# First batch of an attention block: rstd by pairs of tiles, weights scaled as they are rounded, V tiles in thirds between maxima

## What was changed

- Statistics of the first batch are aggregated for two tiles at a time, POOL makes the rstd of those two columns alone (and no shift, which only later batches use), and DVE normalises a pair after the statistics of the next pair, with the xT_lo of earlier tiles between. The semaphore counts of `rstd_of` for the later batches go down by one.
- ACT rounds the q weights with the factor SCALE in one instruction, where it scaled them in place first and then rounded them. Their lo parts are made by DVE from the unscaled weights with `scalar_tensor_tensor` (raw * SCALE - hi), behind its last xT_lo; POOL made them before. ACT splits a chunk of weights after each pair of tiles.
- The copy of the first batch's statistics and the scaling of the q bias come later in DVE's program.
- The first four V tiles are projected in thirds of four matmuls with one row after each, where three rows stood ahead of each whole tile. The projection of head 1's first half is cut likewise.

```diff
@@ -291,14 +295,21 @@
                 pool.wait_ge(half_set, 3)
                 def rstd_of(b):
-                    pool.wait_ge(bn_done, b + 1)
+                    pool.wait_ge(bn_done, b)
                     pool.tensor_tensor(rstd[:, :], mean_var[:, :, 1], eps[:, :], ALU.add).then_inc(eps_done, 1)
-                    pool.wait_ge(eps_done, b + 1)
+                    pool.wait_ge(eps_done, b)
...
+
+                def first_rstd_of(i):
+                    pair = slice(2 * i, 2 * i + 2)
+                    pool.wait_ge(first_bn, i + 1)
+                    pool.tensor_tensor(rstd[:, pair], mean_var[:, pair, 1], eps[:, pair], ALU.add).then_inc(first_eps, 1)
+                    pool.wait_ge(first_eps, i + 1)
+                    pool.tensor_tensor(rstd[:, pair], rstd[:, pair], neg_half[:, pair], ALU.pow).then_inc(first_scaled, 1)
...
-                rstd_of(0)
+                for i in range(TT // 2):
+                    first_rstd_of(i)
                 for kc in range(KC):
                     pool.wait_ge(wk_hi_done, kc + 1)
                     pool.tensor_tensor(wqk_lo[:, kc, :, 1, :], wqk_raw[:, kc, :, :, 1], f32(wqk_hi[:, kc, :, 1, :]),
                                        ALU.subtract).then_inc(wk_lo_done, 1)
-                for kc in range(KC):
-                    pool.wait_ge(wq_hi_done, kc + 1)
-                    pool.tensor_tensor(wqk_lo[:, kc, :, 0, :], wqk_raw[:, kc, :, :, 0], f32(wqk_hi[:, kc, :, 0, :]),
-                                       ALU.subtract).then_inc(wq_lo_done, 1)
                 pool.wait_ge(wv_hi_done, 1)
                 pool.tensor_tensor(wv_lo[:, :, :], wv_raw, f32(wv_hi[:, :, :]), ALU.subtract).then_inc(wv_lo_done, 1)
...
                 def keep_stats(b):
 
-                    dve.wait_ge(rstd_done, b + 1)
                     dve.tensor_copy(ln1_stats[:, slice(b * TT, b * TT + TT), 0], mean_var[:, :, 0])
                     dve.tensor_copy(ln1_stats[:, slice(b * TT, b * TT + TT), 1], rstd[:, :]).then_inc(stats_kept, 1)
...
-                for t in range(TT):
-                    stats(0, t)
-                dve.wait_ge(bn_step, TT)
-                aggregate()
-                keep_stats(0)
-                for t in range(TT):
+                for i in range(TT // 2):
+                    for t in (2 * i, 2 * i + 1):
+                        stats(0, t)
+                    dve.wait_ge(bn_step, 2 * i + 2)
+                    for t in (2 * i, 2 * i + 1):
+                        ins = dve.bn_aggr(mean_var[:, t, :], bn6[:, t, :])
+                    ins.then_inc(first_bn, 1)
+                    if i >= 1:
+                        for t in (2 * i - 2, 2 * i - 1):
+                            dve.wait_ge(first_scaled, i)
+                            normalise(0, t)
+                    if i >= 2:
+                        for t in (2 * i - 4, 2 * i - 3):
+                            store_xT_lo(0, t, first_turns[t % 4])
+                dve.wait_ge(first_scaled, TT // 2)
+                for t in (TT - 2, TT - 1):
                     normalise(0, t)
-                    if t >= 2:
-                        store_xT_lo(0, t - 2, first_turns[(t - 2) % 4])
+                for t in range(TT - 4, TT):
+                    store_xT_lo(0, t, first_turns[t % 4])
+                for kc in range(KC):
+                    dve.wait_ge(wq_hi_done, kc + 1)
+                    dve.scalar_tensor_tensor(wqk_lo[:, kc, :, 0, :], wqk_raw[:, kc, :, :, 0], SCALE,
+                                             f32(wqk_hi[:, kc, :, 0, :]), ALU.mult, ALU.subtract).then_inc(wq_lo_done, 1)
                 dve.wait_ge(b_in, 48)
                 dve.tensor_scalar(bqk[0:DH, :], bqk[0:DH, :], SCALE, None, ALU.mult).then_inc(bqk_done, 1)
-                for t in (TT - 2, TT - 1):
-                    store_xT_lo(0, t, first_turns[t % 4])
+                keep_stats(0)
                 for half in range(2):
                     store_qk_lo(0, 0, half, (ps_misc, ps_o)[half])
                 for t in range(4):
...
                     act.wait_ge(wqk_in[kc], 16)
                     act.activation(wqk_hi[:, kc, :, 1, :], wqk_raw[:, kc, :, :, 1], ACT.Copy).then_inc(wk_hi_done, 1)
-                    act.activation(wqk_raw[:, kc, :, :, 0], wqk_raw[:, kc, :, :, 0], ACT.Copy,
-                                   scale=SCALE).then_inc(wq_scaled, 1)
-                    act.wait_ge(wq_scaled, kc + 1)
-                    act.activation(wqk_hi[:, kc, :, 0, :], wqk_raw[:, kc, :, :, 0], ACT.Copy).then_inc(wq_hi_done, 1)
+                    act.activation(wqk_hi[:, kc, :, 0, :], wqk_raw[:, kc, :, :, 0], ACT.Copy,
+                                   scale=SCALE).then_inc(wq_hi_done, 1)
...
-                for kc in range(KC - 1):
+                for kc in range(KC):
+                    for t in (2 * kc, 2 * kc + 1):
+                        store_xT_hi(0, t, first_turns[t % 4])
                     split_wqk(kc)
-                for t in range(TT):
-                    store_xT_hi(0, t, first_turns[t % 4])
-                    if t == 1:
-                        split_wqk(KC - 1)
                 act.wait_ge(wv_in, 16)
                 act.activation(wv_hi[:, :, :], wv_raw, ACT.Copy).then_inc(wv_hi_done, 1)
...
-                def project_v(b, t):
+                def project_v(b, t, first=0, end=12):
                     prods = [(xt, w, kc) for kc in range(KC) for xt, w in ((xT_lo, wv_hi), (xT_hi, wv_lo), (xT_hi, wv_hi))]
-                    for i, (xt, w, kc) in enumerate(prods):
+                    for i in range(first, end):
+                        xt, w, kc = prods[i]
                         ins = pe.matmul(v_bank(b, t), xt[:, kc, t * P:(t + 1) * P], w[:, kc, :], start=(i == 0), stop=(i == 11))
-                    ins.then_inc(v_done, 1)
+                    if end == 12:
+                        ins.then_inc(v_done, 1)
...
                 pe.wait_ge(wv_lo_done, 1)
                 pe.wait_ge(ones_set, 3)
                 for t in range(4):
-                    rows(0, 0, 3 * t, 3 * t + 3)
-                    project_v(0, t)
-                rows(0, 0, 12, 14)
+                    for i in range(3):
+                        project_v(0, t, 4 * i, 4 * i + 4)
+                        rows(0, 0, 3 * t + i, 3 * t + i + 1)
                 free_of_qk(0, 0, 0)
-                project_qk(0, 1, 0, 0, 12)
-                rows(0, 0, 14, 16)
+                for i in range(3):
+                    project_qk(0, 1, 0, 4 * i, 4 * i + 4)
+                    rows(0, 0, 12 + i, 13 + i)
+                rows(0, 0, 15, 16)
```

More of the change, by code:

```diff
@@ L125, in attention_pass @@
         bqk_done = sem("bqk_done")
-        wq_scaled = sem("wq_scaled")
         wq_hi_done = sem("wq_hi_done")
@@ L138, in attention_pass @@
         rstd_step = sem("rstd_step")
+        first_bn = sem("first_bn")
+        first_eps = sem("first_eps")
+        first_shift = sem("first_shift")
+        first_rstd = sem("first_rstd")
+        first_scaled = sem("first_scaled")
         shift_step = sem("shift_step")
@@ L293, in rstd_of @@
                 def rstd_of(b):
-                    pool.wait_ge(bn_done, b + 1)
+                    pool.wait_ge(bn_done, b)
                     pool.tensor_tensor(rstd[:, :], mean_var[:, :, 1], eps[:, :], ALU.add).then_inc(eps_done, 1)
-                    pool.wait_ge(eps_done, b + 1)
+                    pool.wait_ge(eps_done, b)
                     pool.tensor_tensor(shift[:, :], mean_var[:, :, 0], neg_one[:, :], ALU.mult).then_inc(shift_step, 1)
                     pool.tensor_tensor(rstd[:, :], rstd[:, :], neg_half[:, :], ALU.pow).then_inc(rstd_step, 1)
-                    pool.wait_ge(shift_step, b + 1)
-                    pool.wait_ge(rstd_step, b + 1)
+                    pool.wait_ge(shift_step, b)
+                    pool.wait_ge(rstd_step, b)
                     pool.tensor_tensor(shift[:, :], shift[:, :], rstd[:, :], ALU.mult).then_inc(rstd_done, 1)
+                def first_rstd_of(i):
[4 more added lines that the diff above has]
+                    pool.tensor_tensor(rstd[:, pair], rstd[:, pair], neg_half[:, pair], ALU.pow).then_inc(first_scaled, 1)
                 def add_probs(b, h, j):
@@ L547, in split_wqk @@
                     act.activation(wqk_hi[:, kc, :, 1, :], wqk_raw[:, kc, :, :, 1], ACT.Copy).then_inc(wk_hi_done, 1)
-                    act.activation(wqk_raw[:, kc, :, :, 0], wqk_raw[:, kc, :, :, 0], ACT.Copy,
-                                   scale=SCALE).then_inc(wq_scaled, 1)
-                    act.wait_ge(wq_scaled, kc + 1)
-                    act.activation(wqk_hi[:, kc, :, 0, :], wqk_raw[:, kc, :, :, 0], ACT.Copy).then_inc(wq_hi_done, 1)
+                    act.activation(wqk_hi[:, kc, :, 0, :], wqk_raw[:, kc, :, :, 0], ACT.Copy,
+                                   scale=SCALE).then_inc(wq_hi_done, 1)
                 def keep_stats(b):
-                    act.wait_ge(rstd_done, b + 1)
+                    act.wait_ge(rstd_done, b)
```

## The program it belongs to

```
xn = layernorm(x)                                   # no gamma or beta
q, k = split(xn @ W_qk + b_qk)                      # 8 heads of 64
v = xn @ W_v + b_v
o = softmax(q k^T / 8) v                            # per head
x1 = x + (layernorm(o @ W_out + b_out) * ln_gamma + ln_beta + xn) / sqrt(2)
y = layernorm(x1);  y_prev = y shifted by one token
r = sigmoid((mu_r y + (1 - mu_r) y_prev) @ W_r^T)
k = relu((mu_k y + (1 - mu_k) y_prev) @ W_k^T) ** 2
out = x1 + r * (k @ W_v2^T)
```

## Where the time went without the edit

| | before |
|---|---|
| median of 3 runs | 2730.26 us (2729.1 to 2731.37) |
| profiled execution, its own time | 2731.35 us |
| span of its trace | 2729.6 us |
| PE busy | 2630.7 us, 96% |
| PE weight loads (PEld) | 1783.9 us, 65% |
| DVE busy | 1628.0 us, 60% |
| POOL busy | 1523.3 us, 56% |
| ACT busy | 1292.9 us, 47% |
| PE waiting for DVE maxima, 0 to 72 us | 4.5 us in 4 waits |

### Profiler output for the unedited kernel

The page is one execution under the profiler, slowest core; times in us unless marked ns, Lnnn a source line. Parts: engine busy times, 40 slices in busy tenths (PEclk is TensorE's granted clock), DMA queues, the critical chain, the costliest instruction groups (busy, mean ns, idle before and its releaser), DMA issues. The chain is left out here.

```text
span 2729.6 us, 31995 instructions
## 1 busy us (share of the span) xinstructions
PE 2630.7 (96%) x11376; PEld 1783.9 (65%) x11376; DVE 1628.0 (60%) x2675; ACT 1292.9 (47%) x1837; POOL 1523.3 (56%) x819
## 2 busy tenths in 40 slices
PE   5999999999999999999999999999569999999999
PEld 4665666665666666556566655655358888888887
DVE  5555455555546555554554565455278787878785
ACT  2345355444624544453453345344245555556554
POOL 2576567557657756764775676477423333333333
PEclk9999999999999999999999999999779999999999
DMA  2122132121213212121221221113322222222220
GB/s 93 55 51 51 32 86 48 36 81 47 51 28 85 55 40 74 43 55 33 79 53 43 70 55 43 40 43 86 116 93 86 99 83 101 84 100 84 101 77 31
DMA packets 108409, 178.32 MB, mean 65 GB/s; under 512 B 22400, under 2 KB 22912, under 8 KB 108288
## 3 DMA queue, kind: packets, MB, share of 16 engines
q1 hardware_dynamic: 108288, 176.75, 22.5%
HBM read 92.02 MB, written 50.59 MB: 52 GB/s over the span
## 5 line engine op out<-in xcount | busy, mean ns | idle before, releaser
L410 DVE TENSOR_REDUCE half_max<-ps_max 128x1 f32<-128x512 f32 x1024 | 679.9, 687 | 549.6 <-PE ps_max L762 543.2
L313 POOL TENSOR_TENSOR acc<-acc,probs 128x1024 f32<-128x1024 f32 x384 | 914.2, 2381 | 157.6 <-ACT probs L605 109.3
L605 ACT ACTIVATE probs<-ps_st 128x1024 f32<-128x1024 f32 x512 | 522.0, 1023 | 591.6 <-PE ps_st L783 589.4
L794 PE MATMUL ps_o<-probs,v 128*64 128x512 f32 x2048 | 467.7, 598 | 0.0
L782 PE MATMUL ps_st<-qA,kA 128*128 128x512 f32 x1024 | 415.1, 405 | 13.8 <-DMA qB<-max_row 9.4
L783 PE MATMUL ps_st<-qB,kB 65*128 65x512 f32 x1024 | 407.9, 398 | 0.0
L762 PE MATMUL ps_max<-kA,qA 128*128 128x512 f32 x1024 | 386.9, 417 | 9.1 <-DVE half_max L410 4.5
L309 POOL TENSOR_TENSOR acc<-probs 128x1024 f32<-128x1024 f32 x64 | 152.8, 2388 | 292.2 <-ACT probs L605 292.2
L794 PEld LDWEIGHTS ps_o<-probs,v 128*64 128x64 f32 x2048 | 135.6, 136 | 265.3 <-issue 236.5
L762 PEld LDWEIGHTS ps_max<-kA,qA 128*128 128x128 f32 x1024 | 189.0, 189 | 145.2 <-issue 66.1
L782 PEld LDWEIGHTS ps_st<-qA,kA 128*128 128x128 f32 x1024 | 194.6, 190 | 82.1 <-ACT probs L605 32.5
(11 more groups left out here) (172 smaller groups left out, 4634.5 us busy)
## 6 DMA issues: line engine op xcount, KB each, us to landing
stage<-in_L_attn_x_dram SPq DMA_DIRECT2D x32, 512.0 KB, 5.6
qA<-qA SPq DMA_DIRECT2D x128, 128.0 KB, 2.3
kB<-kA SPq DMA_DIRECT2D x128, 128.0 KB, 2.3
o_hi_scratch<-spare SPq DMA_DIRECT2D x128, 128.0 KB, 2.4
o_lo_scratch<-oT SPq DMA_DIRECT2D x128, 128.0 KB, 2.4
o_hi<-o_hi_scratch SPq DMA_DIRECT2D x16, 1024.0 KB, 5.6
o_lo<-o_lo_scratch SPq DMA_DIRECT2D x16, 1024.0 KB, 7.7
xc<-in_L_attn_x_dram SPq DMA_DIRECT2D x16, 1024.0 KB, 5.2
```

What stands on the lines that cost most here:

```text
L313: pool.tensor_tensor(acc[:, :], acc[:, :], probs[:, j, :], ALU.add).then_inc(acc_done, 1)
L410: dve.tensor_reduce(half_max[:, r, kh:kh + 1], ps_max[(j + 1) % 2][:, :], AX_X, ALU.max).then_inc(max_done, 1)
L605: act.activation(probs[:, j, :], ps_st[j % 2][:, :], ACT.Exp).then_inc(exp_done, 1)
L794: ins = pe.matmul(ps_o[half * DH:(half + 1) * DH, :], v[:, j, hd * DH:(hd + 1) * DH], probs[:, j, half * HALF:(half + 1) * HALF], start=(j ...
```

## Forecast, written ahead of the run

Behind the opening PE is busy for 96% of the span, so the opening's gains should reach the end. Gains of 2 and 8.5 us sum to 10.5 off 2730.26 us: predicted 2719.8 us, range 2715.5 to 2725.

## On the chip

The kernel needs nearly the same time, 0.28% less.

| | before | after |
|---|---|---|
| median | 2730.26 us (9 runs, 2729.1 to 2731.86) | 2723.21 us (9 runs, 2720.04 to 2724.78) |
| ratio, 95% interval | | 0.9972 (0.9963 to 0.9981) |
| profiled execution, its own time | 2731.35 us | 2721.03 us |
| span of its trace | 2729.6 us | 2719.2 us |

The kernel is 7.05 us faster by the medians.

What follows compares the result with a forecast made beforehand.

Steps and rivals of the forecast that it cites:

- first term: Opening, before the first head's scores: normalising by pairs fills DVE's idle 3.9 us, so PE's first projection starts 2 us earlier.
- Second term: PE's rows and first V tiles: thirds between maxima remove waits, four products run before the first row; 8.5 us less.
- The sum: Whole kernel: earlier first projection (2 us) plus shorter rows and V tiles (8.5 us), together 10.5 us faster.
- The rival: Opening and V tiles: DVE stretched beside POOL, projection 6 us later, all 71 products slow; 2741 us; chance of slower 0.03.

## Afterwards

### Why the prediction was right on the time and wrong on its first term

The main cause of the measured 7.05 us is the new order on PE: thirds of V tiles between the maxima. The kernel before with the thirds alone took 2723.24 us against 2723.21 for the whole change; the whole change with the old order of rows and V tiles put back took 2730.41 us against 2730.4 for the kernel before. The opening by pairs and the folded scaling brought nothing as they were built: with the old order, PE's first projection started at 28.43 us with the new opening and at 28.41 without. This settles what the medians alone, with intervals of 2.5 to 3 us to either side, would leave open.

**First term, PE's first projection 2 us earlier: wrong, it was 0.03 us.** The prediction let DVE normalise by pairs of tiles, which would fill an idle 3.9 us. That step was right, and too modest: DVE's last xT_lo ended at 20.43 us, 7.9 us earlier than before (28.31). What failed is the price of the four subtractions for wqk_lo that DVE took over from POOL, "at most 4.6 us" at 1.14 us each. They took 7.88 us, all that the pairs had won. The last of them started at 23.3 and took 4.98 us, since POOL's subtraction for wv_lo (22.69 to 27.69) was under way. With POOL held back until DVE was done, the four took 3.58 us, the projection started 3.36 us earlier although x came in later and DVE's last xT_lo with it by 0.94 us, and the kernel took 2718.84 us. The 1.14 us was a mean of another operation (DVE's normalising, 3.41 us for three tiles), taken beside POOL's work, and gave no bound. The prediction also said that POOL would work less beside DVE: it missed that tiles which are ready earlier (ACT's last xT_hi moved from 26.99 to 19.11 us) move ACT's wv_hi behind them from 27.48 to 20.71, and with it POOL's long wv_lo from 29.46 to 22.69, onto DVE's new subtractions. The Trainium skill (SBUF — State Buffer, Who interferes with whom) says that a DVE instruction with two SBUF inputs contends with a GpSimd instruction that reads SBUF, and that the one that comes second blocks until the first is finished; the trace agrees, with 4.98 us beside wv_lo against 0.68 with POOL idle, and with an end at 28.23 us, 0.54 us behind that of wv_lo.

**Second term, 8.5 us in the rows (the matmuls for head 0's maxima) and V tiles: right.** The prediction had the waits for DVE's maxima go, four products run ahead of the first row, and most of the slow spacing of the matmuls go. From the first row to the last two the stretch shrank from 25.5 to 16.6 us, 8.9 us. Of that, 4.5 us are the four waits for maxima (1.68 + 0.87 + 1.02 + 0.92), 0.9 are four products that now run ahead of the first row (4 at 0.23), and 3.5 are left. The slow spacing accounts for 2.7 of these: before, the 13 steps from 39.29 to 45.01 us took 5.7 us, and at 0.23 they take 3.0. The rest is an estimate: a wait is listed from the end of the matmul before it, some 0.40 us behind its start, where the next would have started after 0.23, which makes 0.7 us at four waits. So the prediction took the slow matmuls for too many ("a third of them or so", and 17 in its sum, where 13 came every 0.43). It kept 0.7 us back in case the slow spacing lasted and gave no reason why it should go; it went altogether.

**Why the clock stayed high: partly open.** The slow spacing is the granted clock at 0.50 of full speed. With the old order (three rows, then a whole V tile) the clock fell to 0.50 in this stretch in all three traces, for 6.8 us in both of the kernel before and for 3.4 us with the new opening. With each third ahead of its row, with each third behind its row, and with whole tiles ahead of their rows it stayed at 1.00, in all five traces. Bringing back only the gap ahead of the first row (1.25 us), or only waits between tiles (0.55 to 0.65 us each), did not lower it. What the old order has and none of the others is the gap and a longer first wait (1.67 to 1.68 us) together: in the kernel before PE ran two matmuls from 35.67 to 39.29 us, and that is the likeliest reason. It was not tested by itself, and the longer wait without the gap is not excluded.

**The sum, 10.5 us: near the 10.3 of the two traces, and above the 7.05 of the medians.** The measured 2723.21 us lies 3.4 us above the forecast of 2719.8 and within its range (2715.5 to 2725); without the first term's 2 us the forecast would have been 2721.8. The traces agree with the sum partly by luck: to the 9.1 us at the turn (the small matmul that turns head 0's finished maxima) comes 1.4 us behind it, which the prediction had not, since in the trace of before the clock fell again in the pause at the turn and in that of after it did not. That second fall shows in four of the eight traces of this study, two of them variants of the new order, so it is no sure part of the gain. A late load of x moves all by about 1 us in three of the eight (1.1 us where DVE waited 1.34 us for it, 0.9 where it waited 0.79). These two can make up 2.5 us between executions; that they are what sets the changed kernel's runs apart (2720.04 to 2724.78 us) was not shown, since only one of them was traced.

**The rival, a slower end at 2741 us by stretched DVE operations and slow products:** its first half named the mechanism that took place, at another size. DVE's four subtractions came last and were stretched beside POOL, from 3.58 us with POOL held back to 7.88, which used up what the pairs had won; the projection did not start 6 us later but 0.03 us earlier. Its second half, slow spacing of all products, did not occur.

### What to carry to other kernels

Price an operation that moves to another engine by what runs beside it in its new place, not by its mean elsewhere, and ask which long instruction a faster engine now lets start early: here one wait on POOL was worth 4.4 us (2723.21 to 2718.84). Where PE alternates between products and a reduction with two buffers, spread the few dependent matmuls among the many independent ones (here 7 us by the medians). Putting four independent products ahead of the first dependent one was worth 1.06 us at the turn in one trace, and nothing that the medians show. Test the parts of a change one by one: here one part was the whole gain, and the other won 7.9 us on DVE and lost them to its own subtractions before PE could start.

### What the runs showed of the hardware

- A DVE `scalar_tensor_tensor` of 128 x 512 with both inputs in SBUF took 0.68 us with POOL idle, 1.78 us beside a POOL subtraction of 1.85 us, and 4.98 us beside one of 5.00 us. DVE's xT_lo, which reads one input from PSUM, stayed at 0.67 to 0.69 us with POOL busy.
- POOL's power took 0.71 to 0.88 us for 128 x 2 elements and 1.66 for 128 x 8, so a pair costs about half of what all eight tiles cost.
- After the same pause at the turn of the maxima the clock fell to 0.50 in four of the eight traces and stayed at 1.00 in the other four.
- In the two traces of the kernel before, 7 and 8 matmuls of the first projection came more slowly than every 0.23 us, most of them every 0.43, though the view of windows lists the clock at 1.00 there: the spacing tells more. The Trainium skill (TensorE: Matmul & The Clock Gate, Part 1: The HAM clock gate) says that the number of slow matmuls differs from run to run of one kernel; the two traces agree, by one matmul. The later fall in the V tiles was as long in both: from the third row to the sixth it took 7.30 us (39.29 to 46.59 and 40.53 to 47.83).
